# Queries and keys spread through DRAM: one repeated copy and one wide transfer in place of six narrow ones

## The chip, the cores and the metric

The kernel runs on the 8 cores of one Trainium2 chip, one audio sample of 750 frames on each core, with the same program and no exchange between cores. The time is device microseconds of the slowest core, from one launch that does everything. A core has TensorE (PE in the views), VectorE (DVE), ScalarE (ACT), GpSimd (POOL) and SyncE (SP). SyncE issues all DMAs of this kernel from one queue.

## What is computed

A small audio tower over a sample `x` of 128 x 750:

```python
h = tok(x)                                   # moving averages both ways, then 128 -> 256
h = h + attn0(layernorm(h), Wqvk, Wo)        # 16 heads of 16, causal
h = h + experts(layernorm(h))                # 8 experts, the first choice of each frame
h = h + attn1(layernorm(h), Wqkv, Wo)        # the same with rotary positions
h = h + quantized(layernorm(h), rhs)         # 8 bit product, 256 -> 256
```

An attention layer, per head, is

```python
scores = q @ k.T ; masked where key > query
out = softmax(scores) @ v
```

## The kernel before, in words

**Tokens.** The 750 frames are 6 blocks of 125, taken in 3 pairs (p = 0, 1, 2) of 250 tokens each. All steps are written per pair or per block.

**Score products in parts.** The scores must be accurate to more than bf16, but TensorE is fed bf16. So queries and keys are each split into three bf16 parts, high, mid and low, whose sum is the f32 value. `qk` on ScalarE (L879) copies the PSUM bank into the high part, `qk` on VectorE (L1087) subtracts it, leaving `rest`, `mid` (L885, ScalarE) rounds that to the mid part and `low` (L1097, VectorE) subtracts again. w = 0 is queries, w = 1 is keys. A score product has 96 contraction rows: 6 strips of 16 (a head has 16 dims), where the query strips hold parts `Q_PARTS` and the key strips parts `K_PARTS`, so that six cross products add up in one matmul. Three more rows hold the shift by the row maximum.

**Through DRAM.** A part has its heads and dims over 128 partitions, and the score products want 16 dims on partitions with the heads side by side. `part_out` (L581, "out" in the order) writes the three parts of one w and p in one DMA of 128 x 1500 bf16 (375 KB) to the DRAM tensor `spread`, after the low part is ready. `strips` (L587) waits until that has landed and issues six DMAs of 16 partitions x 8 x 500 bf16 (125 KB each), one for each strip, into `qp` or `kp`. So a pair of blocks takes 2 and 12 DMAs, and there are 3 pairs in each of 2 layers.

**What waits for it.** `max_` on TensorE (L681) computes the score products once to find the row maxima and at the first unit of a round waits on `s_packed` for all 12 strips of the pair. The maxima go through VectorE (L1110 and `split_maxima`, L1128), are transposed on TensorE and copied by ScalarE into `mt` (`shift`, L896), and SyncE writes them as three more rows of `qp` (`shift`, L595). Only then `scores` (L708) recomputes the products with the shift, ScalarE takes the exponential into `probs` (L902), and `values` (L725) multiplies with v. Maxima are found in 7 rounds of a layer: one for pair 0, two for pair 1, four for pair 2.

**The order of the work.** The order on each engine is made by a planner (`program`, L244) at build time: `all_steps` (L157) lists the steps and what each needs, `WORK` (L122) gives each an engine and a cost, and a list scheduler walks through them. SyncE's steps are in it too ("out", "strips", "shift", "store"), with `DMA = 2.0` us for a transfer to land. Each engine then executes its list strictly in order, so a wait in front holds all that is behind it.

**Rotary of layer 1.** `qktok` on VectorE (L1189) takes the product of a block in PSUM, multiplies by cosines (L1192) and, with pairs swapped, by sines (L1196), and adds both (L1202) into `qr`, which TensorE transposes (L661).

## Time and profile before

| | us |
|---|---|
| median of 3 runs, slowest core | 352.52 |
| lowest and highest run | 350.73, 353.45 |
| span of the profiled execution, slowest core (core 7) | 349.1 |
| spans of the other cores in it | 340.7 to 349.0 |

A span goes from a core's first to its last instruction; the time of a run also holds what lies around it. The profile was taken on one execution, and all rows below are of its slowest core.

TensorE is busy 263.7 us of the span, VectorE 208.6, ScalarE 170.4 and GpSimd 61.5. A busy TensorE is not TensorE at its peak: the granted clock, given as a share of 2.4 GHz, is 0.50 in many stretches, which is 1.2 GHz.

### The profile page before, as it was taken

What the parts mean: (1) busy time and instruction counts of PE and PEld (TensorE: products, weight loads), DVE (VectorE), ACT (ScalarE), POOL (GpSimd) and SP (SyncE); (2) the same over time, 40 slices, a digit from 0 to 9 for tenths busy, and PEclk for the clock granted to TensorE, in tenths of its full rate; (3) what the DMA queues carried; (4) which work ended last, traced back from release to release, by engine and by line L of the source; (5) the groups of instructions that cost most, each with busy time, mean ns of one, the idle gap of its engine ahead of it and who ended that gap; (6) DMA issues with size and microseconds to landing.
All of it is one profiled execution on the core that took longest, in us unless ns stands there. A gap on an engine that the chain in (4) does not pass through costs nothing. (4 is left out here: it accounts for less than half of the span.)

```text
span 349.1 us, 5930 instructions; the slowest of 8 cores (340.7 to 349.1 us)
## 1 busy us (share of the span) xinstructions
PE 263.7 (76%) x2146; PEld 185.8 (53%) x2146; DVE 208.6 (60%) x640; ACT 170.4 (49%) x318; POOL 61.5 (18%) x132
## 2 busy tenths in 40 slices
PE   0406855737999999999988689499957999897721
PEld 0204745626666687674654668475635666463401
DVE  5444342735787795777166455458943989991041
ACT  9404440004585778663871252264652666674310
POOL 8014000202322321120021100122210130211010
PEclk9965996956999999999999689659996999996865
DMA  7950298986000000000068139300490000002000
GB/s 141 241 188 5 91 143 166 205 119 76 4 2 3 3 2 2 2 4 1 0 114 133 21 104 129 36 2 0 130 135 7 3 0 3 4 0 61 1 0 29
DMA packets 15208, 20.13 MB, mean 58 GB/s; under 512 B 2147, under 2 KB 12366, under 8 KB 15179
## 3 DMA queue, kind: packets, MB, share of 16 engines
q1 hardware_dynamic: 15179, 19.75, 30.5%
q8 instruction: 17, 0.28, 0.4%
q14 instruction: 12, 0.10, 0.1%
HBM read 14.23 MB, written 5.38 MB: 56 GB/s over the span
## 5 line engine op out<-in xcount | busy, mean ns | idle before, releaser
L909 ACT ACTIVATE probs<-st 125x500 f32<-125x500 f32 x168 | 91.9, 586 | 53.0 <-PE st L721 50.5
L1120 DVE CUSTOM_DVE_ANT_0 aside<-bank,causal 125x500 bf16<-125x500 f32 (+1 forms) x128 | 75.1, 608 | 24.3 <-PE bank L693 23.2
L693 PE MATMUL bank<-kp,qp 96*125 96x250 bf16 (+1 forms) x384 | 71.9, 286 | 22.7 <-DMA kp<-spread 22.3
L721 PE MATMUL st<-qp,kp 99*125 99x250 bf16 (+1 forms) x384 | 66.6, 282 | 11.7 <-DMA qp<-mt 8.6
L693 PEld LDWEIGHTS bank<-kp,qp 96*125 96x125 bf16 x384 | 50.3, 155 | 37.7 <-DMA kp<-spread 23.9
L1123 DVE TENSOR_REDUCE mx<-bank 125x1 f32<-125x250 f32 (+2 forms) x88 | 41.6, 483 | 30.8 <-PE bank L697 17.8
L1008 POOL TENSOR_SCALAR_AFFINE_SELECT probs<-probs 125x500 f32<-125x500 f32 x48 | 30.9, 646 | 153.9 <-ACT probs L909 153.6
L721 PEld LDWEIGHTS st<-qp,kp 99*125 99x125 bf16 x384 | 42.1, 147 | 28.6 <-ACT probs L909 11.0
L739 PE MATMUL acc<-probs,va 125*17 125x250 f32 (+1 forms) x768 | 53.4, 371 | 2.1 <-ACT probs L909 1.3
L865 ACT ACTIVATE xn<-res,offset,rstd 125x256 f32<-125x256 f32 x24 | 13.0, 592 | 25.7 <-POOL offset L999 25.5
L739 PEld LDWEIGHTS acc<-probs,va 125*17 125x17 f32 x768 | 15.2, 98 | 19.0 <-issue 10.2
L637 PE MATMUL bank<-w_first,hidden 128*125 128x256 f32 x12 | 5.8, 655 | 22.1 <-DVE hidden L1037 12.5
L858 ACT ACTIVATE os<-acc 128x250 f32<-128x250 f32 x24 | 9.1, 380 | 20.4 <-PE acc L739 20.4
L1093 DVE TENSOR_TENSOR rest<-bank,parts 128x500 f32<-128x500 f32 x12 | 8.0, 675 | 18.4 <-ACT parts L858 17.6
L858 ACT ACTIVATE va<-bank 125x256 f32<-125x256 f32 x12 | 4.6, 384 | 28.2 <-PE bank L628 28.2
L858 ACT ACTIVATE xt<-bank 128x500 f32<-128x500 f32 (+1 forms) x21 | 12.4, 588 | 9.0 <-PE bank L620 5.3
L637 PEld LDWEIGHTS bank<-w_first,hidden 128*125 128x125 f32 x12 | 3.7, 325 | 23.5 <-issue 12.5
L994 POOL TENSOR_SCALAR veps<-mv 125x2 f32<-125x2 f32 x15 | 3.4, 223 | 71.6 <-DVE mv L1080 71.3
L1085 DVE TENSOR_TENSOR res<-bank,res 125x256 f32<-125x256 f32 x18 | 7.6, 422 | 12.6 <-PE bank L628 7.2
L628 PE MATMUL bank<-w_o,xt 128*125 128x256 f32 x48 | 14.1, 426 | 1.3 <-ACT xt L858 0.7
L653 PE MATMUL bank<-xt,w_qvk 128*128 128x250 f32 x48 | 12.7, 425 | 1.9 <-DVE rest L1093 1.9
L858 ACT ACTIVATE parts<-bank 128x500 bf16<-128x500 f32 x12 | 7.0, 584 | 13.2 <-PE bank L661 8.0
(128 smaller groups left out, 366.0 us busy)
## 6 DMA issues: line engine op xcount, KB each, us to landing
spread<-parts SPq DMA_DIRECT2D x12, 375.0 KB, 3.6
qp<-spread SPq DMA_DIRECT2D x36, 125.0 KB, 4.5
kp<-spread SPq DMA_DIRECT2D x36, 125.0 KB, 6.7
w<-in_w SPq DMA_DIRECT2D x2, 512.0 KB, 14.8
w_qvk<-in_wqvk SPq DMA_DIRECT2D x1, 768.0 KB, 13.5
w_qkv<-in_wqkv SPq DMA_DIRECT2D x1, 768.0 KB, 16.5
out<-res SPq DMA_DIRECT2D x3, 250.0 KB
w_o<-in_wo SPq DMA_DIRECT2D x2, 256.0 KB, 15.8
```

What stands on the lines that cost most here:

```text
L628: last = mm(o[0:TB, 0:D], xt[:, c, t * TB:(t + 1) * TB], weights[:, c], start=(c == 0), stop=(c == KC - 1))
L637: last = mm(o[0:TB, j * D:(j + 1) * D], fwd[:, t * TB:(t + 1) * TB], w_tok, start=True, stop=True)
L653: last = mm(o[:, c * TP:(c + 1) * TP], w_qvk[:, k, col:col + 128], xt[:, k, tokens(p)], start=(k == 0), stop=(k == KC - 1))
L693: last = mm(o[0:TB, j * n + k:j * n + k + w], qp[0:KROWS, p, h0 + j, i % BP * TB:(i % BP + 1) * TB], kp[layer][0:KROWS, (k0 + k) // TP, h0 ...
L721: last = mm(st[n % SBANKS][0:TB, j * nq:(j + 1) * nq], kp[layer][:, kb // BP, h, kb % BP * TB:(kb % BP + 1) * TB], qp[:, p, h, TP - nq:TP] ...
L739: last = mm(acc[32 * j:32 * j + DH + 1, a % ABANKS, TP - nq:TP], va[layer][:, kb, g * GH + j, :], probs[:, n % RING, j * nq:(j + 1) * nq], ...
L858: return nc.scalar.activation(o, i, ACT.Copy)
L865: last = nc.scalar.activation(dst[:, t, :], src[:, t, :], ACT.Identity, bias=offset[:, t:t + 1], scale=rstd[:, t:t + 1])
L909: nc.scalar.activation(probs[:, chunk % RING, half * 500:(half + 1) * 500], st[n % SBANKS][0:TB, 0:500], ACT.Exp, scale=scale).then_inc(s_ ...
L1008: g.affine_select(out=o, in_=o, compare_op=ALU.is_ge, fill=0.0, base=0, pattern=[[0, GH], [1, TB]], channel_multiplier=-1).then_inc(s_mask ...
L1120: ins = v.tensor_tensor_reduce(masked[:, (layer * NUNITS + FIRST_UNIT[r] + u) % ASIDE, 0:n], o[0:TB, 0:n], causal[:, T - n:T], 1.0, NEG, A ...
L1123: ins = v.tensor_reduce(to, o[0:TB, 0:nh * n].rearrange("p (h t) -> p h t", h=nh), AX.X, ALU.max)
```

## The change

Each of the three parts now leaves as soon as it is ready, in a DMA of its own, that writes it to DRAM as many times as the score products need it: the high part 3 times, mid twice, low once. `spread` has the row order of `qp` and `kp` (96 rows of 4000), so `strips` is one DMA of 96 partitions x 4000 bf16 (750 KB). A pair takes 6 and 2 DMAs.

For this a partition must be dim * 8 + head instead of head * 16 + dim. In layer 0 the weight columns are reordered once: ScalarE copies the query and key weights in 4 instructions into `w_qk`, after its setup, when `w_qvk` has been loaded. In layer 1 the add of the rotary step writes its result in the new order, with a step of 8 floats between neighbouring dims. It no longer adds in place, so both blocks of a pair now use the same two buffers, and the second block waits until the add of the first is done. `w_qk` shares its memory with `qr`.

The planner's table gets other costs for the transfers ("out" 3.5 us to land, "strips" 4.5), the three "out" steps of a part, and one issue for "strips"; so the order of all engines can come out differently.

```diff
-Q_PARTS = (0, 0, 0, 2, 1, 1)
-K_PARTS = (2, 1, 0, 0, 0, 1)
-NSTRIP = len(Q_PARTS)
+NSTRIP = 6
+
+COPIES = [[slice(0, 3), slice(4, 6), slice(3, 4)], [slice(2, 5), slice(1, 6, 4), slice(0, 1)]]
...
-    "strips": [("SP", 0.47 * NSTRIP)],
+    "strips": [("SP", 0.47)],
...
-DMA = 2.0
+DMA = {"out": 3.5, "strips": 4.5, "shift": 2.0, "store": 2.0}
...
-            add(("out", layer, w, p), ("low", layer, w, p))
-            add(("strips", layer, w, p), ("out", layer, w, p))
+            for q, split in enumerate(("qk", "mid", "low")):
+                add(("out", layer, w, p, q), (split, layer, w, p))
+            add(("strips", layer, w, p), *[("out", layer, w, p, q) for q in range(3)])
...
-            def part_out(s, layer, w, p):
-
-                sp.wait_ge(s_low[layer], 2 * p + w + 1)
-                sp.dma_start(spread[layer, w, p], parts[w][(layer * NP + p) % 2][:].rearrange("p q c t -> p (q c t)"))\
-                    .then_inc(s_spread[layer][w][p], 16)
+            def part_out(s, layer, w, p, q):
+
+                sp.wait_ge((s_high, s_mid, s_low)[q][layer], 2 * p + w + 1)
+                rows = spread[layer, w, p].rearrange("(s d) (h n) -> (d h) s n", s=NSTRIP, n=KC * TP)[:, COPIES[w][q]]
+                part = parts[w][(layer * NP + p) % 2][:, q].rearrange("p c t -> p (c t)")
+                sp.dma_start(rows, part.unsqueeze(1).broadcast_to(rows.shape)).then_inc(s_spread[layer][w][p], 16)
 
             def strips(s, layer, w, p):
 
-                sp.wait_ge(s_spread[layer][w][p], 16)
-                for strip, q in enumerate((Q_PARTS, K_PARTS)[w]):
-                    to = (qp, kp[layer])[w][strip * DH:(strip + 1) * DH, p]
-                    heads = spread[layer, w, p, :, q * KC * TP:(q + 1) * KC * TP].rearrange("(h d) n -> d h n", d=DH)
-                    sp.dma_start(to.rearrange("d (h c) t -> d h (c t)", c=KC), heads).then_inc(s_packed[layer][p], 16)
+                sp.wait_ge(s_spread[layer][w][p], 3 * 16)
+                sp.dma_start((qp, kp[layer])[w][0:KROWS, p].rearrange("r h t -> r (h t)"), spread[layer, w, p])\
+                    .then_inc(s_packed[layer][p], 16)
...
-                    pe.wait_ge(s_packed[layer][p], 2 * NSTRIP * 16)
+                    pe.wait_ge(s_packed[layer][p], 2 * 16)
...
+                act.wait_ge(s_load["wqvk"], 16)
+                for w in range(2):
+                    for k in range(KC):
+                        last = copy(w_qk[:, k, w].rearrange("p c (d h) -> p c h d", d=DH),
+                                    w_qvk[:, k, w * 2 * D:w * 2 * D + D].rearrange("p (c h d) -> p c h d", c=KC, d=DH))
+                    last.then_inc(s_turned, 1)
...
                 o = await_full(dve, s)
-                v.tensor_tensor(qr[:, t % BP, :].rearrange("p (h d) -> p h d", d=DH),
+                if t % BP:
+                    dve.wait_ge(s_qr, t)
+                turned, swapped = (part(x, t // BP).rearrange("p t d -> p (t d)") for x in (xh, xn))
+                v.tensor_tensor(turned.rearrange("p (h d) -> p h d", d=DH),
...
-                v.tensor_tensor(qr[:, t % BP, :], qr[:, t % BP, :], rot(t), ALU.add).then_inc(s_qr, 1)
+                heads = "p (g h d) -> p g h d"
+                v.tensor_tensor(qr[:, t % BP, :].rearrange("p (g d h) -> p g h d", g=2 * KC, d=DH),
+                                turned.rearrange(heads, g=2 * KC, d=DH), swapped.rearrange(heads, g=2 * KC, d=DH),
+                                ALU.add).then_inc(s_qr, 1)
```

**Where the order moves.** Line numbers of the changed kernel are a few higher. The first place is SyncE's queue in layer 0, from the first part on. `parts0_0` is the queries' buffer of pair 0, `parts1_0` that of the keys, the last digit is the buffer of the two; "waits" names the semaphore (`part_low0` is the low part of layer 0, `spread0_1_0` the landed spread of layer 0, keys, pair 0). Before:

```order
L584 DMA spread<-parts0_0 128x1500 [waits part_low0]
L584 DMA spread<-parts1_0 128x1500 [waits part_low0]
L593 DMA qp<-spread 16x8x500 [waits spread0_0_0]
L593 DMA qp<-spread 16x8x500 x5
L593 DMA kp0<-spread 16x8x500 [waits spread0_1_0]
L593 DMA kp0<-spread 16x8x500 x5
L584 DMA spread<-parts0_1 128x1500 [waits part_low0]
L584 DMA spread<-parts1_1 128x1500 [waits part_low0]
L593 DMA qp<-spread 16x8x500 [waits spread0_0_1]
L593 DMA qp<-spread 16x8x500 x5
L593 DMA kp0<-spread 16x8x500 [waits spread0_1_1]
L593 DMA kp0<-spread 16x8x500 x5
```

and now:

```order
L590 DMA spread<-parts0_0 128x3x500 [waits part_high0]
L590 DMA spread<-parts0_0 128x2x500 [waits part_mid0]
L590 DMA spread<-parts0_0 128x500 [waits part_low0]
L590 DMA spread<-parts1_0 128x3x500 [waits part_high0]
L590 DMA spread<-parts1_0 128x2x500 [waits part_mid0]
L590 DMA spread<-parts1_0 128x500 [waits part_low0]
L590 DMA spread<-parts0_1 128x3x500 [waits part_high0]
L595 DMA qp<-spread 96x4000 [waits spread0_0_0]
L590 DMA spread<-parts0_1 128x2x500 [waits part_mid0]
L590 DMA spread<-parts0_1 128x500 [waits part_low0]
L590 DMA spread<-parts1_1 128x3x500 [waits part_high0]
L595 DMA kp0<-spread 96x4000 [waits spread0_1_0]
```

Before, a whole part set goes out and is followed by its strips. Now the transfers into `qp` and `kp` of pair 0 stand behind the first parts of pair 1, the one into `kp` behind three DMAs of pair 1's queries and the keys' high part.

The second place is the same queue in layer 1, where pair 1's shift rows (`qp<-mt`) and pair 2's parts meet. Before:

```order
L598 DMA qp<-mt 3x16x125 [waits bank2_done]
L584 DMA spread<-parts0_1 128x1500 [waits part_low1]
L584 DMA spread<-parts1_1 128x1500 [waits part_low1]
L593 DMA qp<-spread 16x8x500 [waits spread1_0_2]
L593 DMA qp<-spread 16x8x500 x5
L593 DMA kp1<-spread 16x8x500 [waits spread1_1_2]
L593 DMA kp1<-spread 16x8x500 x5
L598 DMA qp<-mt 3x16x125 [waits bank2_done]
```

and now:

```order
L601 DMA qp<-mt 3x32x125 [waits bank0_done]
L590 DMA spread<-parts0_1 128x3x500 [waits part_high1]
L590 DMA spread<-parts0_1 128x2x500 [waits part_mid1]
L590 DMA spread<-parts1_1 128x3x500 [waits part_high1]
L590 DMA spread<-parts0_1 128x500 [waits part_low1]
L590 DMA spread<-parts1_1 128x2x500 [waits part_mid1]
L590 DMA spread<-parts1_1 128x500 [waits part_low1]
L595 DMA qp<-spread 96x4000 [waits spread1_0_2]
L601 DMA qp<-mt 3x16x125 [waits bank2_done]
L595 DMA kp1<-spread 96x4000 [waits spread1_1_2]
L601 DMA qp<-mt 3x16x125 [waits bank1_done]
L601 DMA qp<-mt 3x8x125 [waits bank0_done]
```

The parts of pair 2 stood behind two shifts, and now stand behind the first (3x32x125) and ahead of the second. The transfer into `kp1` of pair 2 has moved behind the second shift. Further down the same queue, the write of the first 250 result rows (`store` of pair 0) now stands ahead of the last three shifts, where before all three writes ended the queue.

The third place is TensorE in layer 1, where the first scores begin: L721 (L723 now) is a score product, L693 (L695) a product for the maxima, L805 (L807) the query and key product of `qktok`, L814 and L822 the two small products of the last stage's weights. Before:

```order
L814 MATMUL bank3<-identb,w_qvk 128x128 x4
L822 MATMUL bank4<-w_qvk,ones 125x128 x2
L693 MATMUL bank1<-kp1,qp 125x250
L693 MATMUL bank1<-kp1,qp 125x125
L693 MATMUL bank2<-kp1,qp 125x250
L693 MATMUL bank2<-kp1,qp 125x125
L721 MATMUL st0<-qp,kp1 125x250 x2
L721 MATMUL st1<-qp,kp1 125x250 x2
```

and now, a little further on:

```order
L695 MATMUL bank2<-kp1,qp 125x250
L695 MATMUL bank2<-kp1,qp 125x125
L807 MATMUL bank4<-w_qkv,xt 125x512 x2
L807 MATMUL bank3<-w_qkv,xt 125x512 x2
L695 MATMUL bank0<-kp1,qp 125x250
L695 MATMUL bank0<-kp1,qp 125x125
L695 MATMUL bank1<-kp1,qp 125x250
L695 MATMUL bank1<-kp1,qp 125x125
L695 MATMUL bank2<-kp1,qp 125x250
L695 MATMUL bank2<-kp1,qp 125x125
L723 MATMUL st0<-qp,kp1 125x250 x2
L723 MATMUL st1<-qp,kp1 125x250 x2
```

The two `qktok` products of pair 2 (blocks 4 and 5) stood 22 and 23 rows behind the first score product, and stand 8 and 7 rows ahead of it now. Layer 0 has no such move: the steps of TensorE up to the first scores are the same, except that the small product for the experts' bias stands two units of the maxima earlier. On VectorE in layer 0 the low part of pair 2's keys stands two units of the maxima earlier.

## Rows read from the trace of the kernel before

**Rows 1.** The page, first line: span and instructions of the slowest core.

```profile
span 349.1 us, 5930 instructions; the slowest of 8 cores (340.7 to 349.1 us)
```

**Rows 2.** Waits: engine, line, released by: us in total, times, longest.

```profile
PE bank L693 <- DMA kp<-spread: 22.3, 5, 6.5
...
PE st L721 <- DMA qp<-mt: 8.6, 2, 7.6
```

**Rows 3.** Timeline, 36 to 57 us: start us, us, engine, line, operation [idle before].

```profile
36.28 0.59 ACT L858 ACTIVATE parts<-bank 128x500 bf16<-128x500 f32 x1 [2.41 <-PE bank L653]
...
38.34 0.68 DVE L1104 TENSOR_TENSOR parts<-rest,parts 128x500 bf16<-128x500 f32 x1 [0.69 <-ACT parts L858]
...
40.30 0.68 DVE L1104 TENSOR_TENSOR parts<-rest,parts 128x500 bf16<-128x500 f32 x1 [0.69 <-ACT parts L858]
...
41.97 2.72 SPq L593 DMA_DIRECT2D qp<-spread  x6
...
44.73 2.78 SPq L593 DMA_DIRECT2D kp<-spread  x6
...
56.02 0.36 PE L693 MATMUL bank<-kp,qp 96*125 96x125 bf16 x1 [6.47 <-DMA kp<-spread]
```

**Rows 4.** Windows: busy us by engine, granted clock, DMA share, GB/s.

```profile
13.00:20.00 7.00, 3.21 (x8) 2.00 (x6) 0.01 (x1) 0.00 (x0) 0.00 (x0) 0.96 1.03 277
46.00:47.00 1.00, 1.00 (x6) 0.91 (x5) 0.33 (x1) 0.00 (x0) 0.00 (x0) 1.00 1.13 134
```

**Rows 5.** Timeline, 69 to 81 us.

```profile
69.02 0.19 DVE L1145 TENSOR_TENSOR ms<-mr,ms 125x32 bf16<-125x32 f32 x1
...
71.23 2.67 SPq L593 DMA_DIRECT2D qp<-spread  x6
...
73.95 0.89 SPq L598 DMA_DIRECT2D qp<-mt  x1
...
80.66 1.09 PE L721 MATMUL st<-qp,kp 99*125 99x250 bf16 x4 [7.64 <-DMA qp<-mt]
```

**Rows 6.** DMA queue in 187-196, 345-349.1, 176-178.2 us: packets, MB, share.

```profile
q1 hardware_dynamic: 864, 0.77, 61.3%
...
q1 hardware_dynamic: 255, 0.26, 21.2%
...
q1 hardware_dynamic: 144, 0.38, 44.0%
```

**Rows 7.** Timeline, 183 to 264 us.

```profile
183.26 0.67 DVE L1104 TENSOR_TENSOR parts<-rest,parts 128x500 bf16<-128x500 f32 x1
...
187.21 2.92 SPq L593 DMA_DIRECT2D kp<-spread  x6
...
191.62 0.69 DVE L1202 TENSOR_TENSOR qr<-qr,xn 125x512 f32<-125x512 f32 x1
...
194.98 0.37 PE L693 MATMUL bank<-kp,qp 96*125 96x125 bf16 x1 [3.86 <-DMA kp<-spread]
...
222.31 0.89 PE L693 MATMUL bank<-kp,qp 96*125 96x250 bf16 x4 [4.51 <-DMA kp<-spread]
...
263.65 0.78 PE L693 MATMUL bank<-kp,qp 96*125 96x250 bf16 x3 [5.18 <-DMA kp<-spread]
```

**Rows 8.** Windows of the stages behind the last two waits.

```profile
222.40:235.00 12.60, 11.32 (x65) 9.85 (x66) 7.64 (x27) 7.43 (x13) 3.89 (x8) 0.52 0.00 1
258.40:264.00 5.60, 0.42 (x3) 0.35 (x3) 0.00 (x0) 0.70 (x2) 0.00 (x0) 0.80 0.76 86
264.00:270.00 6.00, 6.00 (x54) 3.85 (x52) 2.57 (x9) 1.45 (x3) 0.00 (x0) 0.61 0.01 3
```

**Rows 9.** DVE by form: count, busy us, mean ns, idle before.

```profile
L1202 DVE TENSOR_TENSOR qr<-qr,xh 125x512 f32<-125x512 f32 x3 | 2.1, 693 | 0.1
```

**Rows 10.** ScalarE's timeline, 8 to 30 us.

```profile
29.01 1.09 ACT L865 ACTIVATE xn<-res,offset,rstd 125x256 f32<-125x256 f32 x2 [16.73 <-POOL offset L999]
```

**Rows 11.** DMA issues: count, KB, median us to landing.

```profile
w_qvk<-in_wqvk SPq DMA_DIRECT2D x1, 768.0 KB, 13.5
```

More of the change, by code:

```diff
@@ L274, in way_of @@
             behind = [way_of(u) for u in users[s]]
-            way[s] = sum(d + (DMA if e == "SP" else 0) + HOP for e, d in work[s]) + max(behind + [0])
+            way[s] = sum(d + (DMA[s[0]] if e == "SP" else 0) + HOP for e, d in work[s]) + max(behind + [0])
             if s in after:
@@ L347, in program @@
         else:
-            ended[s] = at + d + (DMA if e == "SP" else 0)
+            ended[s] = at + d + (DMA[s[0]] if e == "SP" else 0)
             del waiting[s]
@@ L368, in sem @@
             return ctx.enter_context(nc.semaphore(name))
-        spread = nc.dram_tensor("spread", (2, 2, NP, 128, 3 * KC * TP), BF16, kind="Internal").ap()
+        spread = nc.dram_tensor("spread", (2, 2, NP, KROWS, H * TP), BF16, kind="Internal").ap()
         w_first = sb("w_first", [128, D + 128])
@@ L428, in tower @@
         rest = sb("rest", [128, 2, KC, TP])
-        qr = sb("qr", [TB, BP, 2 * D])
+        turned_rows = sb("turned_rows", [128, BP * 2 * D])
+        qr = turned_rows[0:TB].rearrange("p (t n) -> p t n", t=BP)
+        w_qk = turned_rows[:].rearrange("p (k w c n) -> p k w c n", k=KC, w=2, c=KC)
         qp = sb("qp", [SROWS, NP, H, TP], BF16)
@@ L471, in tower @@
         s_ones = [sem(f"keys_ones_set{n}") for n in range(2)]
+        s_turned = sem("weights_by_dims")
         s_b2 = sem("b2_split")
@@ L646, in qk @@
                 if layer == 0:
-                    if (w, p) == (0, 0):
-                        pe.wait_ge(s_load["wqvk"], 16)
+                    if p == 0:
+                        pe.wait_ge(s_turned, w + 1)
                     o = take(pe, s, ("xt", 0, p))
                     for c in range(KC):
-                        col = w * 2 * D + c * 128
                         for k in range(KC):
-                            last = mm(o[:, c * TP:(c + 1) * TP], w_qvk[:, k, col:col + 128], xt[:, k, tokens(p)],
+                            last = mm(o[:, c * TP:(c + 1) * TP], w_qk[:, k, w, c], xt[:, k, tokens(p)],
                                       start=(k == 0), stop=(k == KC - 1))
@@ L876, in copied_out @@
                     n, was = divmod(layer * NP + p - 2, NP)
-                    act.wait_ge(s_spread[n][w][was], 16)
+                    act.wait_ge(s_spread[n][w][was], 3 * 16)
             def qk(s, layer, w, p):
@@ L1101, in low @@
                     n, was = divmod(layer * NP + p - 2, NP)
-                    dve.wait_ge(s_spread[n][w][was], 16)
+                    dve.wait_ge(s_spread[n][w][was], 3 * 16)
                 to = parts[w][(layer * NP + p) % 2]
@@ L1183, in gate @@
                 v.tensor_scalar(mk[:, at, 96:96 + E], sel[:, at, :], -NEG, NEG, ALU.mult, ALU.add).then_inc(s_mk, 1)
-            def rot(t):
-                return part((xh, xn)[t % BP], t // BP).rearrange("p t d -> p (t d)")
             def qktok(s, t):
                 o = await_full(dve, s)
-                v.tensor_tensor(qr[:, t % BP, :].rearrange("p (h d) -> p h d", d=DH),
+                if t % BP:
+                    dve.wait_ge(s_qr, t)
+                turned, swapped = (part(x, t // BP).rearrange("p t d -> p (t d)") for x in (xh, xn))
+                v.tensor_tensor(turned.rearrange("p (h d) -> p h d", d=DH),
                                 o[0:TB, :].rearrange("p (h d) -> p h d", d=DH),
@@ L1196, in qktok @@
                 consumed(v.tensor_tensor(
-                    rot(t).rearrange(pairs, f=DH // 2, two=2),
+                    swapped.rearrange(pairs, f=DH // 2, two=2),
                     o[0:TB, :].rearrange(pairs, f=DH // 2, two=2)[:, :, :, ::-1],
```

## The prediction

> **What bounds the kernel now.** I read the waits first. TensorE waited five times, 22.3 us in all, for strips of the keys, and twice, 8.6 us, for the shift rows [rows 2]. Together 30.9 us of a span of 349.1 [rows 1] are waits of TensorE for this one way through DRAM. The timelines show where they lie and that they hold the rest up too: 6.47 us end at 56.02 [rows 3], 7.64 at 80.66 [rows 5], and in layer 1 3.86, 4.51 and 5.18 end at 194.98, 222.31 and 263.65 [rows 7]. The five named make 27.7; two short ones make the other 3.2 us. In the window of the last one VectorE did nothing and ScalarE 0.70 us of 5.6 [rows 8], so such time is lost to all. Then I asked the DMA views why: while strips run, the engines are full (share 1.13) at 134 GB/s, where the weights came in at 277 GB/s and share 1.03 [rows 4]. So it is not issue or latency alone, but slow transfers in a full queue. The wait at 80.66 is the best example: the shift rows, three partitions of `qp`, were issued at 73.95 [rows 5], behind six strips issued from 71.23, and came through only with them. After these waits the granted clock is low: mean 0.52 from 222.4 to 235 and 0.61 from 264 to 270, 0.50 being the lower of the two levels, 1.2 GHz, with TensorE busy 11.32 of 12.6 and 6.00 of 6.0 us [rows 8].
>
> **Prices of the transfers.** Share times 16 engines times the length of the stretch, over packets, is the time of one packet [rows 6]. Strips, 1000 byte pieces into 16 partitions: 0.613 x 16 x 9 / 864 = 102 ns. The result's write, 1024 byte pieces from SBUF to DRAM: 0.212 x 16 x 4.1 / 255 = 55 ns. The parts' write, 3000 byte pieces: 0.440 x 16 x 2.2 / 144 = 108 ns.
> Now the parts leave as (3 + 2 + 1) x 128 = 768 pieces of 1000 bytes for each of w. The nearest row is the result's write, same direction and size: 768 x 55 / 16 = 2.6 us. If the size of the piece made the strips slow, it is 102 ns and 4.9 us; I take 2.6. Against it speaks only that the result's write filled only 0.21 of the engines' time, so 16 engines together are not shown.
> The wide transfer of 768 KB in pieces of 8000 bytes is in no row. Nearest are the weights, large pieces over all partitions: 768 / 277 = 2.8 us. At the strips' 134 GB/s it is 5.7 us. I take 2.8.
> So a pair of blocks costs the DMA engines 2 x (2.6 + 2.8) = 10.8 us. Before it was 2 x (128 x 108 + 768 x 102) / 16 = 11.5 us. The total hardly falls, since twice the bytes are written. What falls is the part behind the last low part, and the idle time of the queue between a landed write and its strips. Fixed time of a transfer: the low part was there at 38.34 + 0.68 = 39.02, the strips were issued at 41.97 [rows 3], less 0.86 us of data (128 x 108 / 16), so 2.1 us, of which I put one ahead of the data and one behind.
>
> The Trainium skill (SBUF — State Buffer, "Door 1: The DMA port swizzle") says that a transfer's speed depends on how many of 16 SBUF ports its partitions reach, and that four neighbours share one. By it 16 partitions reach 4 ports, 109 GB/s (estimate from the page's 436), and 96 reach all 16, the fullest with 8 partitions, 2.35 us for the transfer. The 134 GB/s are a quarter above the first. By this rule a pair takes 9.9 us and my sum is 2.7 us lower.
>
> **Layer 0.** The queries' high part is there at 36.28 + 0.59 = 36.87 [rows 3], data runs from 37.9. Into `kp` of pair 0 come, by the new queue: six writes of pair 0 (5.2), three and one of pair 1 (2.6 + 1.3), and both transfers (5.6), 14.7 us, so landed at 37.9 + 14.7 + 1 = 53.6. That fits what is needed: the last low part of pair 0 is ready at 40.30 + 0.68 = 40.98 [rows 3]. Maxima start 2.4 us before 56.02. They took until 69.21 [rows 5], 13.2 us, so now end at 66.8. Pair 1 is complete one pair's time later, 64.4, in time. Pair 2 ends the queue at 37.9 + 3 x 10.8 = 70.3, and the shift rows, issued some 1 us after 66.8, stand behind it: landed at about 71.8 with their own fixed time. First scores 80.66 - 71.8 = **8.9 us** earlier. Every engine waited there, so I carry it to the end whole.
> SyncE's queue is also a risk: `kp` of pair 0 is now held by three waits for pair 1's parts. They are ready before the data is through, so it costs nothing here.
>
> **Layer 1, pair 0.** The keys' low part is there at 183.93, its strips came at 187.21 and the maxima at 194.98 [rows 7]. Now 0.4 + 2.1 for the write of the low copy and 2.8 + 2.1 for the transfer give 191.4. But TensorE's new order puts the transpose of pair 1's queries ahead, which needs the add that ended at 191.62 + 0.69 = 192.31 [rows 7]. Between 0 and 2.7 us; I take half, 1.4.
>
> **Layer 1, pair 1.** The 4.51 us end at 222.31 [rows 7]. The reads of a pair fall from 768 x 102 x 2 / 16 = 9.8 to 5.6 us and most writes go ahead, so I let the whole wait go: **5.9 us** with the 1.4.
>
> **Layer 1, pair 2.** The steps that make its parts stand ahead of the first scores now, so they land long before they are asked for: **5.2 us** (5.18, [rows 7]). The work is only moved; it fills no wait there, but none is left to fill either.
>
> **The clock.** At full speed the 11.32 us at 0.52 are 5.9, and VectorE's 7.64 us of the 12.6 come next; the 6.00 at 0.61 are 3.7 [rows 8]. At most 5.0 + 2.3 = 7.3 us come back if no wait pulls the clock down, none if another one does. I take 4.
>
> **What is added.** Four copies of weights on ScalarE, each 256 elements like the pair of 1.09 us at 29.01, so 2.2 us; the weights land 13.5 us after an issue at the head of the queue [rows 11], so before 18, and ScalarE idled 16.73 us until 29.01 [rows 10]: hidden with 8 us to spare. If that cover were gone, they would delay the first normalization by 2.2. On VectorE six adds (0.69 each, [rows 9]) write with a step of 32 bytes, and three wait for their predecessor. Behind a waiting one stand the maxima, and TensorE for a free bank. Between 0 and 4.2 us (adds twice as long); I take 1. Here the Trainium skill speaks against the change (SBUF — State Buffer, the note on cachelines below Door 1): neighbours within a 16 byte line are free and each new line costs. The adds' result has one element per line. If that doubled them, the sum would be 3.2 us worse; no row has such a step.
> The first store ahead of three shifts costs nothing as long as its result, ready before, is not late.
>
> **Sum.** -8.9 - 5.9 - 5.2 - 4 + 1 = -23.0 us on a span of 349.1 gives 326.1. The median of the runs is 3.4 above the span, and I keep that: **329.5 us**, 6.5% faster. With my own bounds the likeliest case lies in 318 to 341.
>
> **Rivals.** Let x be the DMA time of a pair, 10.8 above; layer 0 pays 3 (x - 10.8).
> *Small pieces are dear in both directions.* At 102 ns x = 2 x (4.9 + 2.8) = 15.4, layer 0's scores start 3 x 4.6 - 8.9 = 4.9 late, the 1.4 is lost, the rest stays: +4.9 - 4.5 - 5.2 - 4 + 1 = -7.8, 344.7 us. For it: the strips have the same size. Against: the 55 ns.
> *The wide read is slow.* At 134 GB/s x = 2 x (2.6 + 5.7) = 16.6, layer 0 +8.5, layer 1 keeps about 9.2: 352 us, no change. Against: the weights.
> *The doubled bytes choke the queue: slower.* Both prices, x = 21.2, so layer 0 starts its scores 3 x 10.4 - 8.9 = 22.3 late, the wait of pair 1 stays, and only 5.2 and 2 of the clock come back: +22.3 - 5.2 - 2 + 1 = +16, 369 us. It decides from x = 10.8 + 23 / 3 = 18.5 us a pair. For it: 4.6 MB more have to pass in 8 cores at once, and 1.13 means that the engines are full. Against: both nearest rows.
> *All waits go.* 30.9 + 7.3 of clock, 314 us. For it: layer 1's pairs have slack. Against: in layer 0 the data itself ends no sooner than 70.
>
> **Chances.** Forecast 0.60, small pieces 0.14, wide read 0.06, slower 0.08, all waits 0.12. The range 316 to 346 takes in the first two and half of the last, 0.8. A measurement tells about 1%: faster by more 0.86 (forecast, small pieces, all waits), within 1% 0.06 (wide read), slower 0.08.
>
> **What would show it.** In the changed profile: first product for the maxima near 53.6, first score near 71.8, no wait for `kp` over 1 us behind 200, clock above 0.8 in the stage after the first scores of layer 1, packets of the parts near 55 ns and of the wide transfer above 250 GB/s, the rotary add near 0.7 us. It is wrong if a pair's transfers take over 15 us, if TensorE waits for the shift rows past 80, or if the steps brought forward keep VectorE and TensorE from the first scores of layer 1 for longer than the waits that went.

## The result and the profile after

| | before | after |
|---|---|---|
| median, slowest core, us | 351.62 (350.36 to 353.45, 4 runs) | 358.03 (357.69 to 358.59, 4 runs) |
| span of the profiled execution, us | 349.1 | 356.3 |

The ratio is 1.0187 (95% interval 1.0144 to 1.0229). The change makes the kernel 1.9% slower; 329.5 us and "faster" were forecast, and the range (316 to 346) does not hold the time. Runs that one die disturbed are left out of the ratios, so a median of all runs can stand a little off its ratio.

First the waits of the changed kernel (engine, line, released by: us in total, times, longest), the rows that answer to [rows 2]:

```profile
PE bank L695 <- DMA kp<-spread: 21.9, 3, 16.4
...
PE st L723 <- DMA qp<-mt: 7.4, 3, 3.8
```

The total hardly moved (29.3 us against 30.9), but the five waits for keys have become three, and one alone is 16.4 us. Where it lies, and what SyncE did ahead of it, is in the timeline (answers to [rows 3] and [rows 5]):

```profile
36.76 5.73 SPq L590 DMA_DIRECT2D spread<-parts  x7
...
46.02 0.33 SPq L595 DMA_DIRECT2D qp<-spread  x1
...
53.34 0.33 SPq L595 DMA_DIRECT2D kp<-spread  x1
53.41 0.59 ACT L866 ACTIVATE parts<-bank 128x500 bf16<-128x500 f32 x1 [4.53 <-DMA spread<-parts]
...
61.80 0.33 SPq L595 DMA_DIRECT2D qp<-spread  x1
...
65.78 0.36 PE L695 MATMUL bank<-kp,qp 96*125 96x125 bf16 x1 [16.38 <-DMA kp<-spread]
...
78.14 0.33 SPq L595 DMA_DIRECT2D qp<-spread  x1
...
89.48 1.09 PE L723 MATMUL st<-qp,kp 99*125 99x250 bf16 x4 [3.78 <-DMA qp<-mt]
```

The first product for the maxima comes at 65.78 (56.02 before, 53.6 forecast), the first scores at 89.48 (80.66 before, 71.8 forecast). The transfers into `qp` and `kp` of pair 0 were issued at 46.02 and 53.34, so what is late are the writes that each of them waits for. The queries' transfers of the three pairs are issued at 46.02, 61.80 and 78.14, so a pair takes 16.1 us; the forecast's x was 10.8. The windows (busy us by engine, granted clock, DMA share, GB/s) part the writes from the wide transfer:

```profile
39.00:41.50 2.50, 1.98 (x9) 1.81 (x10) 1.15 (x2) 0.74 (x2) 0.00 (x0) 1.00 1.14 102
...
61.00:64.00 3.00, 0.00 (x0) 0.00 (x0) 0.00 (x0) 0.00 (x0) 0.00 (x0) 0.50 1.02 291
```

From 39 to 41.5 only parts are on the way, and the queue says of that stretch:

```profile
q1 hardware_dynamic: 272, 0.26, 114.3%
```

1.143 x 16 x 2.5 us / 272 is 168 ns for a packet of some 1000 bytes, where 55 ns had been taken [rows 6]. That is a bad stretch. On average, as an estimate, a pair's 16.1 us less two wide transfers of 768 KB at 291 GB/s (2.6 each) leave 5.4 us per w, or 5.4 x 16 / 768 = 112 ns. The wide transfer does run at 291 GB/s.

In layer 1 the same writes are cheap. From 203 to 214 only they are on the way, six of them, and the queue says:

```profile
q1 hardware_dynamic: 1317, 1.28, 35.1%
```

0.351 x 16 x 11 / 1317 is 47 ns a packet, and the six writes of pair 2, from 243 to 252, give the same (0.525 x 16 x 9 / 1599). So the price of a 1000 byte write is no fixed number: it was far over the forecast's 55 ns in layer 0 and under it here.

The page's rows of issues (KB each, us to landing) hold both layers:

```profile
spread<-parts SPq DMA_DIRECT2D x12, 375.0 KB, 7.2
...
kp<-spread SPq DMA_DIRECT2D x6, 750.0 KB, 7.0
...
spread<-parts SPq DMA_DIRECT2D x12, 125.0 KB, 6.4
```

The writes of 125 KB take nearly as long to land as those of 375 KB: they stand in one queue.

The rotary add (the first two rows are before, the third is after) and the four copies of the weights:

```profile
L1202 DVE TENSOR_TENSOR qr<-qr,xn 125x512 f32<-125x512 f32 x3 | 2.5, 849 | 0.1
L1202 DVE TENSOR_TENSOR qr<-qr,xh 125x512 f32<-125x512 f32 x3 | 2.1, 693 | 0.1
...
L1210 DVE TENSOR_TENSOR turned_rows<-xh,xn 125x512 f32<-125x512 f32 x6 | 6.5, 1086 | 0.2
```

```profile
15.53 2.04 ACT L866 ACTIVATE turned_rows<-w_qvk 128x256 f32<-128x256 f32 x4 [3.25 <-DMA w_qvk<-in_wqvk]
28.88 1.09 ACT L873 ACTIVATE xn<-res,offset,rstd 125x256 f32<-125x256 f32 x2 [11.31 <-POOL offset L1007]
```

**A balance.** Two marks split both spans: the first scores of layer 0 (80.66 before, 89.48 after) and of layer 1 (225.00 and 239.34).

| us | before | after | difference | forecast |
|---|---|---|---|---|
| to the first scores of layer 0 | 80.66 | 89.48 | +8.8 | -8.9 |
| from there to the first scores of layer 1 | 144.34 | 149.86 | +5.5 | -5.9 |
| from there to the end | 124.1 | 117.0 | -7.1 | -8.2 |

The forecasts are the terms of the sum (the last is -5.2 - 4 + 1). The differences make +7.2, the terms -23.0. Of the 30.2 us between them, 17.7 lie in layer 0 and 12.5 in layer 1 (-1.6 where -14.1 were forecast).

### The profile page after: what moved, and what is told of

Read it like the earlier page. It is cut to its first block, busy times and chain, and to the rows that moved or that the text cites. A ratio compares the mean times of both kernels' runs of the same rounds, so it can differ in the third digit from the quotient of the medians.

```text
span 356.3 us, 5901 instructions; the slowest of 8 cores (342.1 to 356.3 us)
## 1 busy us (share of the span) xinstructions
PE 267.1 (75%) x2146; PEld 185.7 (52%) x2146; DVE 210.4 (59%) x640; ACT 172.6 (48%) x322; POOL 61.1 (17%) x132
## 4 chain that ended last, share of the span: by engine, by line
PE 55%; DMA 23%; ACT 9%; DVE 6%; issue 3%; POOL 1%; SPq 1%; POOLq 0%; ACTq 0%; DVEq 0%
PE st L723 12%; PE acc L741 12%; PE bank L695 10%; DMA spread<-parts 10%; DMA misc<-in_misc 5%; PE bank L631 5%; DMA kp<-spread 5%; DMA qp<-mt 4%; ACT probs L917 4%; PE bank L788 3%; PE bank L807 3%; PE bank L799 3%; PE bank L623 2%; PE bank L752 1%; ACT xn L873 1%
## 5 line engine op out<-in xcount | busy, mean ns | idle before, releaser
L695 PE MATMUL bank<-kp,qp 96*125 96x250 bf16 (+1 forms) x384 | 70.4, 280 | 23.3 <-DMA kp<-spread 21.9
L723 PE MATMUL st<-qp,kp 99*125 99x250 bf16 (+1 forms) x384 | 65.3, 279 | 10.5 <-DMA qp<-mt 7.4
L695 PEld LDWEIGHTS bank<-kp,qp 96*125 96x125 bf16 x384 | 48.4, 149 | 40.0 <-DMA kp<-spread 22.7
L723 PEld LDWEIGHTS st<-qp,kp 99*125 99x125 bf16 x384 | 41.5, 144 | 27.2 <-ACT probs L917 11.2
L640 PE MATMUL bank<-w_first,hidden 128*125 128x256 f32 x12 | 5.7, 649 | 22.0 <-DVE hidden L1045 12.5
L1093 DVE TENSOR_TENSOR res<-bank,res 125x256 f32<-125x256 f32 x18 | 7.5, 420 | 17.1 <-PE bank L631 10.8
L866 ACT ACTIVATE os<-acc 128x250 f32<-128x250 f32 x24 | 9.1, 380 | 15.4 <-PE acc L741 15.3
L631 PE MATMUL bank<-w_o,xt 128*125 128x256 f32 x48 | 14.9, 445 | 1.3 <-ACT xt L866 0.7
L640 PEld LDWEIGHTS bank<-w_first,hidden 128*125 128x125 f32 x12 | 3.7, 325 | 23.4 <-issue 12.5
L807 PE MATMUL bank<-w_qkv,xt 128*125 128x512 f32 x24 | 13.9, 716 | 0.6 <-ACT xt L866 0.4
## 6 DMA issues: line engine op xcount, KB each, us to landing
w_qvk<-in_wqvk SPq DMA_DIRECT2D x1, 768.0 KB, 13.3
```

The costliest lines, as they stand in the source:

```text
L631: last = mm(o[0:TB, 0:D], xt[:, c, t * TB:(t + 1) * TB], weights[:, c], start=(c == 0), stop=(c == KC - 1))
L695: last = mm(o[0:TB, j * n + k:j * n + k + w], qp[0:KROWS, p, h0 + j, i % BP * TB:(i % BP + 1) * TB], kp[layer][0:KROWS, (k0 + k) // TP, h0 ...
L723: last = mm(st[n % SBANKS][0:TB, j * nq:(j + 1) * nq], kp[layer][:, kb // BP, h, kb % BP * TB:(kb % BP + 1) * TB], qp[:, p, h, TP - nq:TP] ...
L807: last = mm(o[0:TB, :], xt[:, c, t * TB:(t + 1) * TB], w_qkv[:, c, 0:2 * D], start=(c == 0), stop=(c == KC - 1))
L866: return nc.scalar.activation(o, i, ACT.Copy)
```

## The experiments

**Transfers by themselves.** Two kernels hold nothing but DMAs from SyncE, each group waited for before the next: the same one on eight cores and on one.

> This kernel computes nothing: it only moves data, on 8 cores, and its output is zeros. Each of eleven groups of DMAs is issued when the one before has landed; a write group moves 1.5 MB from SBUF to DRAM, a read group 0.75 MB. In the changed kernel the copies ran at 60 to 170 GB/s. Theory A (many bytes: DRAM takes a burst of writes quickly and then drains slowly, whatever the piece): all five write groups run alike, under 180 GB/s, the 3000 and 6000 byte pieces too. Theory B (the 1000 byte piece): 3000 and 6000 byte pieces over 300 GB/s, all groups of 1000 byte pieces under 180. Theory C (alignment of pieces to 1024 bytes): only the group of 1024 byte pieces at 1024 byte steps is fast among the small ones. Theory D (copies far apart in DRAM): the group that puts a partition's pieces side by side is fast. Theory E (repeating one source): the group of six distinct parts is fast. Reads: if SBUF's side limits strips, 8000 byte pieces into 16 neighbouring partitions stay near 134 GB/s and every sixth partition is fast with both pieces; if the piece limits, 8000 byte pieces are fast in both places and 1000 byte pieces slow in both.

> The same groups of DMAs on one core only, with the seven others idle; its output is zeros. Theory F (the cores share DRAM and eight writing at once are the limit): the slow write groups of the eight core run are at least 1.5 times as fast here. If the limit is in a core's own DMA engines or SBUF side, each group takes the same time within 15%.

From a group's first issue to that of the next, fixed time included, us, on the slowest core (writes 1.5 MB, two w; reads 0.75 MB):

| group | 8 cores | 1 core |
|---|---|---|
| four writes of 128 x 3000 B, as before | 11.3 | 6.1 |
| the change's six writes with their copies, 1000 B | 15.8 | 7.9 |
| the same pieces, each of its own data, in two writes | 12.6 | 7.1 |
| six writes of 1024 B pieces | 8.7 | 6.0 |
| six writes of 1000 B pieces side by side | 13.4 | 7.3 |
| two writes of 128 x 6000 B | 8.2 | 5.1 |
| read, 96 partitions x 8000 B | 5.2 | 5.0 |
| read, six strips of 1000 B pieces into 16 neighbours | 8.0 | 7.9 |
| read, the same into every sixth partition | 7.1 | 6.1 |

The reads hardly care how many cores run. With eight cores the writes of 1000 and 3000 byte pieces take 1.8 to 2.0 times as long as with one, those of 1024 bytes 1.5 times. A piece of 1000 bytes is hardly smaller than one of 1024, and size alone can't do that. So the next kernel varied where pieces begin and end.

> DMAs alone, from all eight cores, each group waited for before the next. In order: the six writes of copies of the change, 1000 B pieces side by side (copies_a); 1000 B pieces at steps of 1024 B (to1024); full 1024 B pieces (full1024); 960 B pieces side by side (by960); full 1024 B pieces, all shifted by 24 B (shifted); copies_a once more (copies_b); four writes of 128 rows x 3000 B (thirds); four of 128 rows x 3072 B (padded); then reads of 768 KB: 96 rows x 8000 B (wide), the same as 768 pieces of 1000 B at steps of 1024 B, six strips of 16 rows x 8000 B into neighbouring partitions, the same into every sixth partition, and six strips of 128 pieces of 1000 B into every sixth partition from the padded layout. Alignment theory: what is slow is a piece that begins or ends inside an aligned block of memory, so full1024 takes about 8.7 us (as the group of 1024 B pieces took before), by960 (960 = 15 x 64 B) about 9, to1024 10 to 12, shifted about as long as copies_a, 13 to 16, and padded 9 against 11.3 for thirds. Rival, bytes from eight cores alone: full1024, by960 and shifted all take within 10% of copies_a per byte, and the 8.7 us came from that group's other shape. Reads: wide 5.2, 768 pieces 6 to 7, neighbours 6.7 or more, every sixth partition 5.3, the last 7.

Timeline of SyncE in it (start us, us from first to last issue, transfers):

```profile
4.10 3.90 SPq L412 DMA_DIRECT2D copies_a<-src  x6
18.24 3.84 SPq L412 DMA_DIRECT2D to<-src  x6
29.21 3.84 SPq L412 DMA_DIRECT2D full<-src  x6
37.84 3.83 SPq L412 DMA_DIRECT2D by<-src  x6
44.57 3.84 SPq L412 DMA_DIRECT2D shifted<-src  x6
61.82 3.84 SPq L412 DMA_DIRECT2D copies_b<-src  x6
76.08 2.31 SPq L412 DMA_DIRECT2D thirds<-src  x4
86.74 2.30 SPq L412 DMA_DIRECT2D padded<-src  x4
92.99 0.33 SPq L412 DMA_DIRECT2D dst<-copies_a  x1
98.68 0.69 SPq L412 DMA_DIRECT2D dst<-to  x1
105.47 2.64 SPq L412 DMA_DIRECT2D dst<-copies_a  x6
112.72 3.70 SPq L412 DMA_DIRECT2D dst<-copies_b  x6
118.44 3.81 SPq L412 DMA_DIRECT2D dst<-padded  x6
```

The difference of two starts is a group's time: 1000 bytes side by side 14.1 and 14.3; on a step of 1024, 11.0; full 1024 byte pieces 8.6; 960 bytes side by side 6.7; the 1024 byte pieces shifted by 24 bytes 17.3, twice as long for the same bytes. 3000 bytes against 3072: 10.7 and 6.3. These are of the slowest core. On the six cores 0 to 5 the copies took 13.5 to 13.9 and, the second time, 11.3 to 12.5, the full pieces 8.2 to 8.5, the shifted ones 15.7 to 17.1, and 3000 against 3072 bytes 8.3 to 8.9 and 6.0 to 6.4, so the sizes vary and the ranking does not. The windows of the full and the shifted pieces hold the rates:

```profile
31.50:36.00 4.50, 0.00 (x0) 0.00 (x0) 1.00 1.09 224
...
48.00:60.00 12.00, 0.00 (x0) 0.00 (x0) 1.00 0.99 93
```

The engines are full in both, so each packet takes longer. The rival (bytes alone) fell. 960, 1024 and 3072 are multiples of 64, 1000 and 3000 of no more than 8; whether the chip wants 64, 32 or 16 no run tells, nor why 960 bytes were faster than their 6% fewer bytes explain. Reads of 8000 byte pieces: one wide 5.7, neighbours 7.3, every sixth partition 5.7.

**The strips alone.** The kernel before, with the rows of a strip six partitions apart:

```diff
-to = (qp, kp[layer])[w][strip * DH:(strip + 1) * DH, p]
+to = (qp, kp[layer])[w][strip:KROWS:NSTRIP, p]
```

> The kernel before with one edit: strip s goes to every sixth partition (6 d + s) and not to 16 neighbours; a permutation of the contraction rows, the same for queries and keys. If neighbouring partitions limit the strips, their packets fall from 102 ns toward 60, the waits for keys and shift rows (30.9 us) shrink by half, and the kernel is 3 to 6% faster than before (330 to 342 us). If the 1000 byte pieces limit them, packets stay at 100 ns and the time within 1%.

335.84 us, ratio 0.9434 (0.9296 to 0.9571): most of what the forecast had wanted, from one slice. In the page's issues the strips of `kp` land in 3.2 us, where they took 6.7:

```profile
kp<-spread SPq DMA_DIRECT2D x36, 125.0 KB, 3.2
```

**Each part written once.** The change without its copies: `spread` has 3 x 16 rows, a part is written once, and six transfers of 16 x 8000 bytes read them, into neighbours (a_single) or every sixth partition (a_single6).

> The changed kernel, but each part is written to DRAM once (375 KB for each of queries and keys) and read by six DMAs of 16 partitions x 8000 bytes. Theory that the doubled writes in small pieces are the whole loss: writes cost 1 to 2 us less each and the keys of pair 0 land before 60 us. If 16 neighbouring partitions limit reads, strips stay at 134 GB/s and the time is near before, 347 to 354; if the piece limited them, 330 to 340.

> As a_single, with the strips in every sixth partition. If SBUF's side was the limit of strips, this is the fastest of the four, 322 to 338 us, with the keys of pair 0 in by 50 us and reads over 220 GB/s. If not, it equals a_single.

1.0129 (1.0025 to 1.0233) and 0.9882 (0.9804 to 0.9961). The strips of `kp` land in 7.5 us in the first and 3.1 in the second. Long pieces are no help in neighbouring partitions; the slow side is SBUF. But a_single6 had been expected to be the fastest so far, and its ratio lies 0.045 over that of b_step6: that was left to explain.

**The prices alone.** The planner had got new prices for transfers. The change with the old ones, and before with the new ones:

```diff
-    "strips": [("SP", 0.47 * NSTRIP)],
+    "strips": [("SP", 0.47)],
...
-DMA = 2.0
+DMA = {"out": 3.5, "strips": 4.5, "shift": 2.0, "store": 2.0}
```

> The changed kernel with the planner costs of before (2.0 us to land, 2.82 for strips), so mostly the order of before with the new transfers. If the new order costs something, it is faster than the changed kernel (358); if the order hides part of the slow writes, slower, near 365. I expect 355 to 362.

> The kernel before with the planner's prices of the change alone (3.5 and 4.5 us for the transfers, 0.47 us for the issue of the strips), which moves a few instructions on each engine and no transfer's size. Theory 'the writes': 349 to 355 us, no difference to before. Rival 'the new order costs the time': 355 us or more.

1.012 (0.9961 to 1.028) and 0.9868 (0.9798 to 0.9937). The new prices alone do before no harm; it is 1.3% faster with them. The other run tells little: its interval holds the ratio of the change, 1.0187, and 1 as well.

**Aligned pieces.** The parts' tiles get 512 columns for 500, the 12 more are zeroed and written along, and each piece in DRAM begins at a multiple of 1024 bytes. a_pad is the whole change so, b_pad is the kernel before so, and b_step6_pad that one with the strips six apart.

```diff
-        spread = nc.dram_tensor("spread", (2, 2, NP, KROWS, H * TP), BF16, kind="Internal").ap()
+        spread = nc.dram_tensor("spread", (2, 2, NP, KROWS, H // KC * PITCH), BF16, kind="Internal").ap()
...
-                part = parts[w][(layer * NP + p) % 2][:, q].rearrange("p c t -> p (c t)")
+                part = padded[w][(layer * NP + p) % 2][:, q]
```

> The change with every 1000 B piece in DRAM made 1024 B long and 1024 B aligned (the parts' tiles get 12 zeroed columns, which are written along, and the transfer back leaves them out); the layer of x is loaded into other tiles. Theory 'the copies' writes of 1000 B pieces are slow from eight cores at once' (copies of one w at some 8 us where 2.6 were forecast): the writes fall to 4.5 to 5.5 us per w, the three waits of the max products (21.9, 3, 16.4 us now) lose 8 to 14 us together, and the time comes to 340 to 349 us. Rival 'the new order and the longer chain of SP do it, whatever the writes cost': 355 to 361 us, the waits where they are.

> The kernel before with its strips landing in every sixth partition (as in b_step6, 335.8 us) and its DRAM pieces padded to 1024 B, 3072 B per partition. Alignment theory: the one write per w of 0.77 MB in the pair falls from 2.8 to 2.2 us, six of them twice on the way: 331 to 336 us. Rival 'a 3000 B piece loses nothing by its ends': 334 to 339 us, as b_step6.

> The kernel before with nothing but its pieces in DRAM padded and aligned (3072 B written per partition, 1000 B pieces read at steps of 1024 B); strips still land in 16 neighbouring partitions. With b_step6 (335.8) and b_step6_pad (329.85) it completes a square. If the two edits add up, it lies 6 us under before: 344 to 349 us. If the strips into neighbouring partitions hide the gain of the aligned writes: 349 to 353. If a read of unaligned 1000 B pieces had been slow as well, and not the partitions: 336 to 342.

a_pad takes 338.15 us, 0.9642 (0.9598 to 0.9686): the same change, 20 us faster with its pieces aligned. Two lesser things differ too: the wide transfer is now cut into pieces of 1000 bytes, and `x` is loaded into other tiles. Neither is tested alone, but b_pad loads `x` so as well, and all its edits together gain 1.6%. The waits for keys of a_pad, and its issues:

```profile
PE bank L698 <- DMA kp<-spread: 6.9, 1, 6.9
```

```profile
spread<-parts SPq DMA_DIRECT2D x12, 384.0 KB, 3.2
kp<-spread SPq DMA_DIRECT2D x6, 750.0 KB, 7.5
```

The writes land in 3.2 us where they took 7.2, and 15 us of waits for keys are gone. Before with padding alone is at 0.9836 (0.9781 to 0.9891), with both edits at 329.85 us, 0.9272 (0.9209 to 0.9336): the square of strips and padding is 1, 0.9434, 0.9836, 0.9272, and the product of the two single ones, 0.928, is the corner.

**What a_pad still lacked.** It was 8.6 us over the forecast, and from 50 to 56 its engines are full:

```profile
50.00:56.00 6.00, 0.95 (x5) 0.49 (x4) 1.27 (x2) 1.90 (x4) 0.00 (x0) 0.91 1.10 295
```

My theory was that the bytes of the copies cost this.

> The change without its copies: each part written once in aligned 1024 B pieces, then read by six transfers per w, each into every sixth partition. Order of the work, planner's prices, added copies of the weights and strided sums are the change's. a_pad took 338.15 us with the copies; the forecast for it had been 329.5. Theory 'what a_pad still lacks is the bytes of the copies, its DMA engines being full from 48 to 68 us': 328 to 333 us, near b_step6_pad's 329.85, and strips to landing 2.8 to 3.2 us. Rival 'the order, the strided sums and the waits on three parts cost it': 335 us or more.

337.79 us, 0.9574 (0.9536 to 0.9612), without the copies. In this order of the work they cost next to nothing, and the theory fell. Yet b_step6_pad, with the same transfer sizes, takes 329.85. Two things stand between them, the order (three "out" steps per w and the prices) and the layout (strided sums, copied weights). So each alone, and the order of before under a_pad. The edit of the steps, which goes with the old prices, is:

```diff
-            for q, split in enumerate(("qk", "mid", "low")):
-                add(("out", layer, w, p, q), (split, layer, w, p))
-            add(("strips", layer, w, p), *[("out", layer, w, p, q) for q in range(3)])
+            add(("out", layer, w, p), ("low", layer, w, p))
+            add(("strips", layer, w, p), ("out", layer, w, p))
```

> b_step6_pad (329.85) with the planner's part of the change alone: each w's parts go out in three steps as each is ready, at the change's prices, so that the instructions stand as in a_single6_pad; heads stay contiguous, sums and weights as before. Theory 'the order costs the 8 us': 336 to 340 us. Rival 'the layout (strided sums, copies of the weights) costs them': 328 to 332.

> a_single6_pad (337.8) with the planner of before (one step per w that issues all three writes once the low part is there, 2.0 us for a transfer), so that the order is that of before; the layout is the change's. Theory 'the order': 329 to 332 us. Rival 'the layout': 336 to 339.

> a_pad (338.15: the copies and the wide transfer, all in aligned 1024 B pieces) with the planner of before in the same way. Theory 'the order': 329 to 334 us, so that the forecast's 329.5 for the change's own idea would have been reached with aligned pieces and the old order. Rival 'the layout or the bytes of the copies': 336 to 341.

> a_single6_pad (337.8) with the prices of before alone; parts still go out in three steps. If it is the prices that order the scores late: 329 to 333 us. If it is the three steps per w: 335 to 339.

| ratio to before | order of before | order of the change |
|---|---|---|
| layout of before | 0.9272 (0.9209 to 0.9336) | 0.956 (0.9478 to 0.9642) |
| layout of the change | **0.9325 (0.9279 to 0.9371)** | 0.9574 (0.9536 to 0.9612) |

All four are aligned, write each part once and have the strips six partitions apart; only the first, b_step6_pad, writes a w in one DMA and not in three. The order costs 0.025 to 0.029 of the ratio, the layout no more than the intervals. s6p_oneout, 328.68 us (327.86 to 328.87), and b_step6_pad, 329.85, are the two fastest kernels; their intervals overlap. a_pad_oneout has 334.53, 0.9477 (0.9417 to 0.9537): with the copies, the old order gives 3.6 us of the 8.6, 0.017 of the ratio. What remains against s6p_oneout, 0.015, goes with the copies and with one wide transfer in place of six strips; that it is the bytes is argued, not shown. s6p_oldprice, 0.9516 (0.9403 to 0.9629), does not tell prices from steps.

What the order does is seen in SyncE's queue, layer 0. First a_single6_pad, then s6p_oneout:

```profile
50.45 6.72 SPq L593 DMA_DIRECT2D spread<-parts  x11
57.21 3.68 SPq L600 DMA_DIRECT2D qp<-spread  x6
60.94 3.71 SPq L600 DMA_DIRECT2D kp<-spread  x6
64.69 3.71 SPq L600 DMA_DIRECT2D qp<-spread  x6
68.45 3.71 SPq L600 DMA_DIRECT2D kp<-spread  x6
72.21 86.71 SPq L607 DMA_DIRECT2D qp<-mt  x7
```

```profile
50.58 3.69 SPq L603 DMA_DIRECT2D qp<-spread  x6
54.31 3.73 SPq L603 DMA_DIRECT2D kp<-spread  x6
58.08 3.09 SPq L596 DMA_DIRECT2D spread<-parts  x6
61.82 3.68 SPq L603 DMA_DIRECT2D qp<-spread  x6
65.55 0.82 SPq L610 DMA_DIRECT2D qp<-mt  x1
66.42 4.01 SPq L603 DMA_DIRECT2D kp<-spread  x6
```

With three steps per w the planner sends the parts of pairs 1 and 2 ahead of pair 1's strips, and the shift rows behind both reads of pair 2, not between them: issued at 72.21, not 65.55. The first scores of layer 0 follow at 75.92 and 69.78, those of layer 1 at 221.82 and 205.72; 6.3 of these 16.1 us come back behind. The executions differ by 3.3 us already when the first query products of layer 0 start (33.32 and 30.02), ahead of all that these queues show. On the eight cores of the execution before, this start lies anywhere between 28.0 and 32.7.

## Why the prediction was wrong

**The step that failed: the copies' price.** "The nearest row is the result's write, same direction and size: 768 x 55 / 16 = 2.6 us." In layer 0 it is 5.4 us on average, 112 ns a packet. The row was near in size and not in what counted: its pieces are 1024 bytes long, the parts' are 1000, and it filled 0.21 of the engines' time. The text named the second ("so 16 engines together are not shown") and missed the first. It also took one price for both layers. All of [rows 6] lies in layer 1 or at the end, and there the price held: 47 ns from 203 to 214 on the same core. No row of [rows 6] would have warned of layer 0; the parts' own write, 108 ns for 3000 bytes, is cheaper still by the byte. That the cores write at the same moment in layer 0 and have drifted apart by layer 1 would fit the one core's times, but no run shows it.

**The rivals.** With x = 16.1 the rival "small pieces are dear" (15.4) has the price of layer 0 right, and with it that layer: 3 x (16.1 - 10.8) - 8.9 = +7.0, measured +8.8. Its reason was only half right, as size is not what makes them dear. It had 0.14, and gave 344.7 us because it kept the forecast's gains in layer 1. The slower rival was to decide from x = 18.5; the kernel became slower at 16.1, for the same reason. "The doubled bytes choke the queue" was not its cause either: a_pad writes 2% more bytes and is 20 us faster.

**Layer 0.** -8.9 forecast, +8.8 measured. In a_pad the first scores stand at 76.19, -4.5, and its queries' transfers are issued at 44.08, 53.60 and 63.38, 9.7 us a pair: with aligned pieces the price is no worse than forecast. So 13.3 of the 17.7 us go with the alignment. Of the other 4.4, 1.4 are a later start of the profiled core, whose first query product stands at 34.11 in a_pad and at 32.70 before. The last 3.0 stay open. SyncE's queue was called a risk that "costs nothing here". With the copies that holds: from the first query product to the first scores a_pad takes 42.1 us and a_pad_oneout, with the old order, 42.9. Without them, in the pair of queues above, the new order costs 2.8 (42.6 against 39.8). Besides, ScalarE waited 4.53 us until 53.41 for a parts' tile that was still being written; the forecast had no term for it, and what it cost is not shown.

**Layer 1.** -14.1 forecast, -1.6 measured. The waits for keys did go: of 3.86, 4.51 and 5.18 us [rows 7] one of 1.42 is left, at 204.84. But the time did not follow them. "The work is only moved; it fills no wait there" was the second step that failed: what came ahead of the first scores holds them up. They follow the first product for the maxima by 34.5 us (30.0 before, with a wait of 4.51 in it), and the two `qktok` products that were moved stand right ahead of them with 6.08 us. The windows are that whole stretch in the changed kernel and in a_pad, and the stage behind it in the changed kernel:

```profile
204.84 0.37 PE L695 MATMUL bank<-kp,qp 96*125 96x125 bf16 x1 [1.42 <-DMA kp<-spread]
...
232.93 6.08 PE L807 MATMUL bank<-w_qkv,xt 128*125 128x512 f32 x8 [0.36 <-ACT xt L866]
```

```profile
204.84:239.34 34.50, 31.16 (x163) 24.53 (x164) 17.33 (x46) 9.56 (x20) 1.34 (x4) 0.72 0.36 87
...
190.44:220.38 29.94, 25.82 (x166) 19.78 (x165) 17.84 (x46) 10.92 (x22) 2.63 (x8) 0.89 0.42 106
...
240.00:256.00 16.00, 13.75 (x143) 9.41 (x141) 14.74 (x46) 11.39 (x24) 5.08 (x8) 1.00 0.48 134
```

The stretch takes 29.9 us in a_pad, with the same order, and 23.2 in a_pad_oneout, with the old one. So the order holds the first scores up by 6.7 us; 5.5 of them come back behind (116.7 against 122.2 to the end), but 1.8 more are lost ahead of it. By the marks of the balance layer 1 gives -7.5 in a_pad, -10.6 in a_pad_oneout and -12.1 in s6p_oneout. Of the 12.5 us, then, 5.9 go with the alignment, 3.1 with the order and 1.5 with the copies, in these executions; 2.0 are left. The 5.9 are not waits for transfers. 4.6 of them lie in the stretch above, where TensorE is busy 31.16 us at a granted clock of 0.72 and in a_pad 25.82 us at 0.89. Why the clock was lower is not shown. Behind the first scores it came back as forecast, 1.00 where it had been 0.52 [rows 8]; its low stretches are now earlier, 0.50 from 55 to 64 in the long wait, and 0.72 here.

**The wide transfer.** 277 GB/s forecast, 291 measured. Right. By the rule cited there (the Trainium skill, SBUF — State Buffer, "Door 1: The DMA port swizzle") narrow strips into neighbours are slow for their partitions. The runs agree in direction, b_step6 above all. In size they do not: the wide transfer, 2.35 us as estimated by the rule, takes 2.6 at 291 GB/s, and by themselves six strips take 7.3 against 5.7 us, fixed time included, so what one strip reaches does not bound six together.

**What was added.** The add takes 1086 ns, not near 0.7. Before, three of the six took 693 ns and the other three 849; [rows 9] has the first alone. So the six cost 6.5 us against 4.6, 1.9 more. A doubling, as it had been tried on the note on cachelines (the Trainium skill, SBUF — State Buffer), is not reached: 1.4 times on average. The layout as a whole is within the intervals of the table. The copies of the weights took 2.04 us at 15.53 and ended 11 us ahead of the next normalization, hidden as said.

**Luck in the total.** s6p_oneout has the marks 69.78, 205.72 and 326.1, that is -10.9, -8.4 and -3.7, together -23.0 us, just what was forecast. But the forecast's terms were -8.9, -5.9 and -8.2, so no single one is met. 2.7 us of the first are an earlier start of the profiled core (30.02 against 32.70), and the kernel is another one: aligned, without the copies, in the old order. It shows that some 23 us can be had on this path, not that each term was judged rightly.

## What to carry to other kernels

Price a transfer from a stretch in which all cores do the same at once and the queue is full, and look at where its pieces begin and end, not only at their length. With eight cores writing together, 1000 byte pieces took up to 1.8 times as long as 1024 byte ones, and padding the parts' tiles and the DRAM tensor was worth 20 us here. The same write was cheap in layer 1, so a price from one stage need not hold in another. Before more bytes are written to make a transfer wide, try to spread the partitions of the narrow one, which was one slice and 5.7%. And when a step is split into three in a planner, read the queue of the engine that issues them: what came behind may now wait for all three. Last, compare stages from a mark inside the kernel: the start of the attention alone varied by over 4 us from core to core.

## What the runs showed of the hardware

- Writes to DRAM from eight cores at once: 1024 byte pieces 8.6 us per 1.5 MB, shifted by 24 bytes 17.3; 3072 against 3000 bytes 6.3 and 10.7; 960 bytes side by side 6.7. One core alone: 6.0 for 1024 and 7.3 for 1000 bytes side by side. So what is dear is the unaligned piece while all cores write.
- Within one execution of the changed kernel the same 1000 byte writes took 168 ns a packet in a bad stretch of layer 0 (39 to 41.5 us), an estimated 112 ns on average there, and 47 ns in layer 1 (203 to 214 us).
- Reads show no such doubling: six strips of unaligned 1000 byte pieces took 8.0 us with eight cores and 7.9 with one into neighbours, 7.1 and 6.1 into every sixth partition. 96 x 8000 bytes (8000 is a multiple of 64) took 5.2 and 5.0.
- 16 neighbouring partitions against every sixth, 1000 byte pieces: six strips took 8.0 and 7.1 us by themselves. Inside the kernel one strip of `kp` needed 6.7 and 3.2 us from issue to landing, where two groups and writes overlap.
- An add of 125 x 512 f32 on VectorE took 1086 ns when it wrote with a step of 32 bytes, and 693 or 849 ns without.
